# Half taps, a deeper ring, im2col in two parts, and a product of constants behind each first-layer step

**Profile.** How to read it: one execution, slowest core, us unless ns; L and a number is a source line. 1 busy time by engine, 2 the same in 40 slices (tenths; PEclk the granted TensorE clock), 3 DMA queues, 4 the chain that set the end, 5 groups by cost and what they waited for, 6 DMA issues and landing times.

```text
span 1220.9 us, 20665 instructions
## 1 busy us (share of the span) xinstructions
PE 1025.9 (84%) x7112; PEld 446.4 (37%) x7112; DVE 799.1 (65%) x1946; ACT 823.3 (67%) x1971; POOL 197.9 (16%) x277
## 2 busy tenths in 40 slices
PE   0665769997776689999898899999888999999498
PEld 0442323333333323334444333344444333344143
DVE  6547449998655389987554599967454899863001
ACT  0444669996665589996566699986666899833111
POOL 0004112225001112223110122210011222200000
PEclk9977769999676779999899899999999799999799
DMA  8993690000434970003231295013330500000500
GB/s 234 231 246 102 241 306 2 1 2 17 113 88 112 327 221 2 1 2 93 76 87 53 58 333 180 2 29 97 100 84 8 117 1 2 1 9 14 116 7 20
DMA packets 94470, 113.98 MB, mean 93 GB/s; under 512 B 8270, under 2 KB 80414, under 8 KB 94366
## 3 DMA queue, kind: packets, MB, share of 16 engines
q1 hardware_dynamic: 91984, 109.79, 33.2%
q10 hardware_dynamic: 2382, 2.88, 0.8%
HBM read 51.10 MB, written 48.11 MB: 81 GB/s over the span
## 4 chain that ended last, share of the span: by engine, by line
PE 28%; ACT 21%; issue 9%; DVE 4%; SPq 1%; DMA 1%; POOL 0%; DVEq 0%; ACTq 0%; POOLq 0%
ACT probs L645 17%; PE acc L947 15%; PE work L790 3%; PE acc L864 2%; PE acc L802 2%; PE acc L963 2%; PE work L823 2%; PE work L853 1%; ACT factor L650 1%; DVE probs L1219 1%; ACT rounded L621 1%; ACT probs L629 1%; DVE clipped L1169 1%; SPq L471 1%; DMA x_hv<-x 1%
## 5 line engine op out<-in xcount | busy, mean ns | idle before, releaser
L645 ACT ACTIVATE probs<-work,neg_max 128x448 f32<-128x448 f32 (+1 forms) x700 | 434.8, 650 | 14.2 <-DVE neg_max L1185 14.2
L1185 DVE TENSOR_REDUCE neg_max<-work 128x1 f32<-128x448 f32 (+1 forms) x700 | 393.4, 615 | 14.3 <-PE work L853 14.3
L864 PE MATMUL acc<-probs,clipped 128*64 128x448 f32 (+3 forms) x1600 | 335.9, 501 | 2.3 <-POOL clipped L589 2.2
L621 ACT ACTIVATE rounded<-work 128x784 int16<-128x784 f32 x288 | 232.7, 819 | 154.7 <-PE work L790 151.8
L853 PE MATMUL work<-k,q 96*64 96x448 bf16 x1372 | 252.1, 387 | 23.0 <-POOL k L575 10.4
L947 PE MATMUL acc<-x_hv,chosen 128*64 128x392 f32 x1280 | 247.8, 502 | 2.3 <-DMA x_hv<-x 2.3
L1169 DVE TENSOR_SCALAR clipped<-rounded 128x784 bf16<-128x784 int16 x288 | 133.7, 475 | 174.0 <-ACT rounded L621 172.2
L790 PE MATMUL work<-tiles,w_lhs 96*64 96x392 bf16 x1152 | 178.2, 389 | 73.5 <-DVE probs L1219 26.6
L853 PEld LDWEIGHTS work<-k,q 96*64 96x64 bf16 x1372 | 78.6, 110 | 290.3 <-ACT probs L645 270.5
L589 POOL TENSOR_TENSOR clipped<-v_bias,v_factor 128x256 f32<-128x256 f32 (+1 forms) x200 | 108.0, 561 | 363.2 <-DVE v_factor L1202 334.2
L645 ACT ACTIVATION_READ_ACCUMULATOR probs<-work,neg_max 128x1 f32 (+1 forms) x700 | 155.1, 222 | 0.0
(11 more groups left out here) (177 smaller groups left out, 633.8 us busy)
## 6 DMA issues: line engine op xcount, KB each, us to landing
tiles<-im2col SPq DMA_DIRECT2D x288, 152.2 KB, 2.7
im2col<-parts SPq DMA_DIRECT2D x27, 1218.0 KB, 17.5
x_hv<-x SPq DMA_DIRECT2D x32, 406.0 KB, 7.7
im2col<-parts SPq DMA_DIRECT2D x36, 304.5 KB, 8.7
out<-shared SPq DMA_DIRECT2D x32, 98.0 KB, 2.2
xf<-in_x SPq DMA_DIRECT2D x6, 406.0 KB, 16.4
x_hv<-in_L_conv_w ACTq DMA_DIRECT2D x1, 2304.0 KB, 11.5
xf<-in_x SPq DMA_DIRECT2D x4, 98.0 KB, 3.0
```

Of the source, the lines that this page charges most:

```text
L621: act.activation(rounded[:, n % RING], work[:, at:at + 2, 0:CH], ACT.Copy).then_inc(round_done, 1)
L645: act.activation(probs[0:rows, odd, u], work[0:rows, energy_bank(t % TURN, u), 0:KEYS], ACT.Exp, bias=neg_max[0:rows, odd, u:u + 1], accum ...
L864: mm = pe.matmul(acc[C * h:C * h + C, s, 0:n], v_scaled[0:rows, odd, u, :], probs[0:rows, odd, u, at:at + n], start=(t == 0), stop=(t == N ...
L1185: dve.tensor_reduce(neg_max[0:rows, t % 2, u:u + 1], work[0:rows, energy_bank(t % TURN, u), 0:KEYS], AX.X, ALU.max, negate=True).then_inc( ...
```

**Starting point.**

- median of 3 runs: 1220.1 us (1213.36 to 1229.3)
- the profiled execution: 1222.66 us, its span 1220.9 us, granted clock 0.907
- busy share of the span: PE 84%, PEld 37%, DVE 65%, ACT 67%, POOL 16%
- DMA: 113.98 MB, 93 GB/s over the span
- idle of PE ahead of L790, 0 to 176 us: 40.0 us, 25.9 of it put down to the DMA that fills the tiles
- idle of PE ahead of L790, 548 to 694 us (round 1): 8.0 us; a product of it takes 347 ns there

**Reference program.**

```python
x = _L0_conv_ref(x, ...)   # for every 16 of the 576 products of a 3x3 conv: psum = A @ sign(W); q = round(clip(psum/16, -16, 15));
                           # sum of the 36 q, wrapped to 8 bits, times 16 times scale per channel
x = _L1_conv_ref(x, ...)   # q, k (8 channels), v (64); softmax(q^T k) over all 3136 pixels; gamma * out + x
x = _L2_conv_ref(x, ...)   # depthwise 3x3, bn, relu, channels with max < 4.0 set to 0; 1x1, bn, relu, channels with max < 0.001 set to 0
x = _L3_conv_ref(x, ...)   # router over the pooled image takes 2 of 8 experts (3x3 conv 64->128, bn, silu, 1x1 to 64, bn)
                           # result: silu(bn(1x1 conv)) + gated experts + x
```

**Change tried.**

- The ring of rounded and clipped steps has 7 places where it had 4; rounded and clipped share their bytes, so a rounding waits for the sum 7 steps back. The two double PSUM banks remain (DEPTH 2).
- The 72 first-layer steps of a round are spread over 64 of the 80 blocks; their sums follow 3 to 6 blocks later (3 before).
- A depthwise tap, its relu and its maximum are done in two halves, each in a block of its own.
- Behind each first-layer step of the opening round and of round 0 stands a pair of products of constants (`keep_busy`), whose result nothing reads.
- The im2col of image 0 is written in two parts (four before), the second between tile loads; expert weights are loaded and turned later.
- The input of the experts of image 3 is copied to memory of its own, `front`, which the tiles of the first layer used before, during round 3; before, it was copied when the experts of image 2 had finished.

```diff
-RING = 4
+RING = 7
...
+    Plan(tuple(2 + 2 * k for k in range(2 * KK)), 38, 39, 42, (44, 46), 51, 53, 55, 57, 59),
+    Plan(tuple(2 + 4 * k // 3 for k in range(2 * KK)), 26, 27, 30, (32, 34), 47, 49, 51, 53, 55),
+    Plan(tuple(2 + 4 * k // 3 for k in range(2 * KK)), 26, 27, 30, (32, 34), 47, 49, 51, 53, 55),
+    Plan(tuple(1 + k // 2 for k in range(2 * KK)), 27, 28, 40, (43, 45), 52, 55, 57, 61, 62),
...
+def step_block(b, j):
+    if b < 0:
+        return j * 64 // STEPS
+    return (j - 2) * 64 // (STEPS - 2) if j >= 2 else -1
...
+def sum_block(b, j):
+    late = 6 if j % NPAIR == 0 else 5 if j < STEPS - 4 else 4 if j < STEPS - 2 else 3
+    return max([max(step_block(b, j), 0) + late] + ([sum_block(b, j - 1)] if j % NPAIR else []))
...
+DEPTH = {b: 2 for b in RINGS}
...
-        clipped = sb("clipped", [P, RING, 2, CH], BF16)
+        clipped = rounded[:].bitcast(BF16)
...
-        x3_h, x3_v = x3_hv[:, 0], x3_hv[:, 1]
+        x3_h, x3_v = [x3_hv[:, 0], front[:, 0]], [x3_hv[:, 1], front[:, 1]]
...
             def copy_x3(e):
                 sp.wait_ge(z_done, e * 2 + 2)
-                if e == 0:
-                    sp.wait_ge(pads_zeroed, 2)
-                else:
+                sp.wait_ge(pads_zeroed, 4 if e == B - 1 else 2)
+                if 0 < e < B - 1:
                     sp.wait_ge(conv_mm, e * NCONV)
...
-            for s in range(NSUB):
-                load_first(s)
+            load_first(0)
+            load_first(1)
             first_im2col(0)
             load_tiles(0, 0, 5)
-            first_im2col(1)
-            first_im2col(2)
-            load_tiles(0, 5, 10)
-            first_im2col(3)
+            first_im2col(1, 0, 2)
+            for l in range(5, 12):
+                load_tiles(0, l, l + 1)
+                first_im2col(1, l - 3, l - 2)
             load_x(1)
-            load_tiles(0, 10, LOADS)
+            load_tiles(0, 12, LOADS)
...
+            def keep_busy(b):
+                bank = W2_BANK if b < 0 else CONV_BANK
+                for half in range(2):
+                    pe.matmul(acc[C * half:C * half + C, bank, 0:CH], w0_lhs[:, 0, half, :],
+                              w0_lhs[:, 0:4].rearrange("r g h o -> r (g h o)")[:, 0:CH], start=True, stop=True)
...
                 for m in range(BLOCKS):
                     if ahead:
-                        sums(b, m)
-                        if m < STEPS and (b < 0 or m >= 2):
-                            main_step(b, m)
+                        for j in SUMS[b][m]:
+                            sum_step(b, j)
+                        for j in MAINS[b][m]:
+                            main_step(b, j)
+                            if e < 0:
+                                keep_busy(b)
...
-            def tap(b, k):
+            def tap(b, k, i):
                 y, x = divmod(k, 3)
-                src, w = x2_pad[:, y:y + HROWS, x:x + W], dw_w[:, k:k + 1]
+                r0, n = HROWS // 2 * i, HROWS // 2
+                src, w = x2_pad[:, y + r0:y + r0 + n, x:x + W], dw_w[:, k:k + 1]
```

More of the change, by code:

```diff
@@ L135, in ring_order @@
     for m in range(BLOCKS):
-        if ahead and m < STEPS and (b < 0 or m >= 2):
-            items.append(("main", m))
+        if ahead:
+            items += [("main", j) for j in MAINS[b][m]]
         if b >= 0 and m in PLANS[b].pw:
             items.append(("pw", PLANS[b].pw.index(m)))
[L140 to L143, removed]
+        if ahead and m in QK_AT[b]:
+            items.append(("qk", QK_AT[b][m]))
+        if ahead and m in V_AT[b]:
+            items.append(("v", V_AT[b][m]))
     return items
@@ L274, in build @@
         edges_zeroed, pads_zeroed = sem("edges_zeroed"), sem("pads_zeroed")
-        x_first, im_first = [sem(f"x_first{s}") for s in range(NSUB)], [sem(f"im_first{s}") for s in range(NSUB)]
+        x_first, im_first = [sem(f"x_first{s}") for s in range(2)], [sem(f"im_first{s}") for s in range(2)]
         first_split, first_parts = sem("first_split"), sem("first_parts")
@@ L355, in build, with ring_banks, ring_free @@
         NLOADS = len(loads)
[L358 to L367, removed]
+        def ring_banks(b, kind, i):
+            k = RINGS[b].index((kind, i)) % DEPTH[b]
+            return (work[:, 2 * k:2 * k + 2] if k < 2 else acc[:, CONV_BANK:CONV_BANK + 2])[:, :, 0:CH]
+        def ring_free(b, kind, i):
+            at = RINGS[b].index((kind, i)) - DEPTH[b]
+            if at < 0:
                 return
-            before, k = RINGS[b][at - 2]
+            before, k = RINGS[b][at]
             if before == "main":
@@ L379, in slot_free, with v_bank @@
                 nc.tensor.wait_ge(v_done, NSUB * (b + 1) + k + 1)
+        def v_bank(b, s):
+            k = RINGS[b].index(("v", s)) % DEPTH[b]
+            return work[:, 2 * k] if k < 2 else acc[:, CONV_BANK]
         def energy_bank(place, u):
@@ L422, in load_x, with first_im2col @@
                 sp.dma_start(xf[C:P, 0:HIN - 1, :].rearrange("c y x -> c (y x)"), img[:, HW - (HIN - 1) * W:]).then_inc(x_in, 16)
-            def first_im2col(s):
+            def first_im2col(s, lo=0, hi=KK):
                 sp.wait_ge(first_parts, s + 1)
-                for k in range(KK):
-                    at = (k // 3) * PITCH + k % 3 + SUB * s
-                    sp.dma_start(im_by_tap[0][k][:, :, SUB * s:SUB * s + SUB], parts[:, :, at:at + SUB]).then_inc(im_first[s], 16)
+                for k in range(lo, hi):
+                    at = (k // 3) * PITCH + k % 3 + 2 * SUB * s
+                    sp.dma_start(im_by_tap[0][k][:, :, 2 * SUB * s:2 * SUB * s + 2 * SUB], parts[:, :, at:at + 2 * SUB])\
+                      .then_inc(im_first[s], 16)
             def im2col(n):
@@ L462, in copy_x3 @@
                 sp.wait_ge(z_done, e * 2 + 2)
-                if e == 0:
-                    sp.wait_ge(pads_zeroed, 2)
-                else:
+                sp.wait_ge(pads_zeroed, 4 if e == B - 1 else 2)
+                if 0 < e < B - 1:
                     sp.wait_ge(conv_mm, e * NCONV)
-                for dst, at, off, copied in ((x3_h, 0, 0, x3_h_in), (x3_h, C, 1, x3_h_in),
-                                             (x3_v, 0, 0, x3_v_in), (x3_v, C, PITCH, x3_v_in)):
+                i = e // (B - 1)
+                for dst, at, off, copied in ((x3_h[i], 0, 0, x3_h_in), (x3_h[i], C, 1, x3_h_in),
+                                             (x3_v[i], 0, 0, x3_v_in), (x3_v[i], C, PITCH, x3_v_in)):
                     for h in range(2):
@@ L508, in _ @@
                     store(b - 1, 1)
+                if b == B - 1:
+                    copy_x3(b)
                 if b < B - 1:
@@ L553, in split @@
                 if n == 1:
-                    for s in range(NSUB):
+                    for s in range(2):
                         pool.wait_ge(im_first[s], 16 * KK)
@@ L651, in tile, with y_relu @@
                                scale=-1.0).then_inc(factor_done, 1)
[L653 to L657, removed]
+            def y_relu(b, i):
+                act.wait_ge(tap_done, b * 2 * KK + 2 * KK - 1 + i)
+                half = dw_y[:, HROWS // 2 * i:HROWS // 2 * i + HROWS // 2]
+                act.activation(half, half, ACT.Relu, bias=bn_bias[:, 0:1], scale=bn_scale[:, 0:1]).then_inc(y_done, 1)
             def z_relu(b, i):
-                at = slot(b, "pw", i)
                 act.wait_ge(pw_mm, b * 2 + i + 1)
                 act.activation(x3[:, b % 2, 2 * ROWS * i:2 * ROWS * i + 2 * ROWS, 1:1 + W].rearrange("p (s r) x -> p s r x", s=2),
-                               work_px[:, at:at + 2], ACT.Relu, bias=bn_bias[:, 1:2], scale=bn_scale[:, 1:2],
+                               ring_banks(b, "pw", i).rearrange("p s (r x) -> p s r x", x=W), ACT.Relu,
+                               bias=bn_bias[:, 1:2], scale=bn_scale[:, 1:2],
                                accum_out=stat[:, b % 2, 10 + i:11 + i]).then_inc(z_done, 1)
@@ L696, in image_round @@
                 for m in range(BLOCKS):
-                    if ahead and m < STEPS and (b < 0 or m >= 2):
-                        round_step(b, m)
+                    for j in MAINS[b][m] if ahead else ():
+                        round_step(b, j)
                     if e >= 0 and m % NBLK == 0 and m > 0:
@@ L710, in image_round @@
                         act.activation(bn_r[:], bn_v[:], ACT.Sqrt).then_inc(root_done, 1)
[L711 to L714, removed]
+                    if ahead and m - 1 in QK_AT[b]:
+                        second_part(b, QK_AT[b][m - 1])
+                    if ahead and m in QK_AT[b]:
+                        first_part(b, QK_AT[b][m])
                 if e >= 0:
@@ L760, in setup @@
                           for e in range(E)])
-                if m >= 8 and m % 2 == 0 and m < 8 + 2 * E:
-                    e = (m - 8) // 2
+                if m >= W1_AT and m % 2 == 0 and m < W1_AT + 2 * E:
+                    e = (m - W1_AT) // 2
                     if e == 0:
@@ L822, in qk_step @@
                     for half in range(2):
```

(43 more changed lines are left out.)

181 lines of the change are left out of this document (86 added, 95 removed).

**Effect.** Change in run time: -5.1%.

The changed kernel takes 1159.84 us (median of 3 runs, 1156.85 to 1160.87), the kernel before 1220.1 us: a ratio of 0.9494, with a 95% interval of 0.9391 to 0.9598. The span of the profiled execution is 1159.1 us (before 1220.9), its granted clock 0.964 (before 0.907).

A forecast was written before the change was run, and what follows sets the result against it. TensorE, waiting or at low clock in four places, was taken as the limit, not ScalarE or VectorE. Savings of 20 (end), 20 (round 0), 12 (opening) and 12 (rounds 1 and 2) made 64 us: 1156 us, range 1120 to 1188.

The forecast's parts named there:

- The end: Last experts' input copy: with its own memory it falls under image 2's experts, removing about 20 us of TensorE standing still.
- Round 0: First round after attention: higher clock from constants, less their cost, plus fewer waits, about 20 us off.
- the net 8: Round 0: clock saves about 20 us on 83 us and 6 on q and k products; 72 constant pairs cost 18 us.
- the deeper ring and half taps take perhaps 12 us of the waits: Round 0: waits of first-layer and summing products, 17.5 and 15.2 us, mostly for VectorE, fall by perhaps 12 us.
- The opening round: DMA-fed start: two im2col parts start some 10 us later, but tiles keep coming and clock rises, about 12 us off.
- fewer waits give 6 us each: Rounds 1 and 2, mostly TensorE work: fewer waits take 6 us off each.
- The strongest other way: Whole kernel: clock stays low, constants cost 64 us, late start 10, only the end's 20 return: 1274 us; slower given 0.04.

**Why the prediction came out right in total, and where it missed.**

1156 us were predicted with a range of 1120 to 1188; it took 1159.84 us. The change was forecast to take off 64 us and took off 60. The measured gain has three seats: the opening round (19.6 us), round 0 (24.3 us) and the end (19.7 us). The main causes: in round 0, the new pace (72 first-layer steps in 64 blocks, sums five or six blocks behind their step), with which the sums wait less for VectorE and which, with the products of constants, brings a clock of 0.92 where it was 0.71; at the end, the early copy; in the opening round, the im2col in two parts with tile loads between them. Undoing one alone cost 16.4 us at the end for the copy, 11.6 us in the opening round for the two parts and 7.8 us in round 0 for the pace; with whole taps the pace is worth 20.2 us there.

**The end: 20 us forecast, 19.7 measured.** Right. With the copy made to wait for image 2's experts again, 16.4 us came back. The other 3.3 us are most likely the order of the queue: in the kernel before, the copy also stood behind stores that waited for the last results, and was issued 2.5 us after the last product had ended, in the experiment 1.6 us before.

**Round 0: about 20 us forecast, 24.3 measured, by other means.** The prediction gave the constants 26 us of clock less 18 us of their own, net 8. The net was about right, its terms were not: without them the changed kernel lost 5.0 us in this round, and added to the kernel before they gave 6.6 us. But the constants were busy 26.0 us and not 18 (the 0.25 us a pair stood on no row; it was 0.37 us), TensorE's busy time did not fall by the net 8 us (81.4 us without them, 80.7 with them), and most of the gain was idle time, 32.9 to 28.6 us.

The step "the deeper ring and half taps take perhaps 12 us of the waits" failed in its means. One after the other, round 0 went from 133.6 us to 127.0 with the constants, 125.4 with the ring of 7 and the new places of the other work, 117.1 with half taps, and 109.3 with the new pace. So at the old pace ring and half taps are worth 9.9 us, close to the forecast, but the pace, which the prediction left out, does the same job: with it and whole taps round 0 took 105.2 us, and half taps add nothing. Without either it took 125.4 us and the sums waited 13.7 us, against 6.3 us with the new pace alone. The prediction also counted only the waits and gave all of the clock to the constants; in fact 14.8 of the pace's 20.2 us came through TensorE's busy time, at a clock of 0.97 where it was 0.84. Whether the later sums or the denser steps do it was not run apart.

The Trainium skill, "TensorE: Matmul & The Clock Gate", section "A second HAM failure mode: psum-queue depth-cycling", describes a kernel whose short idle times between groups of products made the clock go back and forth. The trace here agrees: no wait of TensorE in round 0 of the kernel before was longer than 3.3 us except one of 4.9 us at its end, and its mean clock of 0.71 lies between the two levels.

**The opening round: about 12 us forecast, 19.6 measured.** The mechanism was right and its size was not. The first step was to come 10 us later and came 3.1 us later (31.54 to 34.67 us). With four parts again TensorE stood 21.0 us without tiles and the round grew by 11.6 us. Between 35 and 57 us the DMA moved 323 GB/s with two parts and 266 GB/s with four. The constants gave 8.1 us in the kernel before, but only 2.4 us once the tiles came in time. Along this path the sum closes: 176.5 us, 168.4 with the constants, 168.5 with the later weights, the ring and the new pace besides, 156.9 with two parts. The price of the new pace here is 3.1 us (153.8 us with the old one), so by this sum the later expert weights and the rest of the change gave about as much; that was not run alone.

**Rounds 1 and 2: 12 us off forecast, 3.1 us more measured.** This step, "fewer waits give 6 us each", failed in sign. The cause is the pace. In the ten rounds with experts that were profiled with the new pace (five kernels) they took 134.0 to 138.5 us, mean 137.1; in the four with the old pace and the rest of the change, 130.6 to 133.2 us, mean 132.2. In the kernel before, with and without the constants, which leave these rounds alone, the four took 132.1 to 140.1 us, mean 135.9 us. The rest of the change thus gave 3.7 us a round of the 6 forecast, and the new pace took 4.9 us back. Of what the 5 us consist is only partly seen: in round 1 TensorE was idle 17.5 us with the new pace and 15.1 with the old (138.3 less 120.8, 133.1 less 118.0), and busy 2.8 us longer; which wait costs it, and which half of the pace, was not isolated.

**The strongest other way, 1274 us with a clock that stays low,** was off in its premise: the constants raised the clock of round 0 from 0.71 to 0.85 in the kernel before and from 0.78 to 0.92 in the changed one. Even at 0.78, without them, the changed kernel took 1168 us.

The total was close because errors cancelled: 11.9 us better than forecast in the opening round and round 0, 15.1 us worse in rounds 1 and 2. What the new pace gives to round 0 it takes from the opening round and from rounds 1 and 2: with the old pace and half taps the kernel took 1155.83 us, with the old pace and whole taps 1157.93 us, against 1159.84 us as changed. Neither is shown to be faster than the changed kernel, as the intervals of the ratios overlap (0.9445 to 0.9542 and 0.9424 to 0.9504 against 0.9391 to 0.9598).

**What to carry to other kernels.**

Where TensorE waits a little at every step and its clock is below full, a reordering that shortens the waits can count twice, once as idle time and again in the busy time of everything else: here 5.4 and 14.8 us in one round. A product of constants also raises the clock but spends most of what it wins, here 5 to 7 us net in a round of 110 to 130 us with some 26 us of busy time spent. One order of the work can be right in a round with room and wrong in one that TensorE fills, so a pace is to be judged stretch by stretch: here a pace that gave 8 us in one round and took 5, 5 and 3 us in three others left the total about where it was. Two measures against the same wait do not add up: each alone took 8 and 20 us off the round, both together 16. Before a last stage, give its input a buffer of its own, and look at what stands ahead of its copy in the same queue.

**What was not expected of the hardware.**

A clip of VectorE, 0.36 to 0.37 us by itself, took 2.6 us, seven times as long, while GpSimd split the next image. The timeline of VectorE in the opening round after (L1199 is the clip, L1176 and L1177 copies out of PSUM):

```profile
80.85 2.60 DVE L1199 TENSOR_SCALAR rounded<-rounded 128x784 bf16<-128x784 int16 x1
83.37 0.68 DVE L1176 COPY table<-acc 128x512 f32<-128x512 f32 x1
83.97 0.27 DVE L1177 COPY table<-acc 64x128 f32<-64x128 f32 x1
84.17 4.29 DVE L1199 TENSOR_SCALAR rounded<-rounded 128x784 bf16<-128x784 int16 x2
...
97.78 0.37 DVE L1199 TENSOR_SCALAR rounded<-rounded 128x784 bf16<-128x784 int16 x1 [1.32 <-ACT rounded L650]
```

and that of GpSimd at the same time:

```profile
79.96 3.26 POOL L596 TENSOR_TENSOR xf<-xf,parts 128x1680 f32<-128x1680 f32 x1
83.29 1.60 POOL L590 CAST parts<-xf 128x1680 bf16<-128x1680 f32 x1
84.97 3.27 POOL L596 TENSOR_TENSOR xf<-xf,parts 128x1680 f32<-128x1680 f32 x1
```

The clip that began at 80.85 us ended at 83.45, when the subtraction of GpSimd had ended (83.22 us), and the pair that began at 84.17 ended at 88.46, after the second one (88.24 us); the copies out of PSUM between them, beside a cast of GpSimd, kept their usual times. The Trainium skill, "SBUF — State Buffer", section "Terms", says that VectorE and GpSimd take one pair of SBUF ports in turn, each for a whole instruction, and the one that comes second is held up entirely; these rows agree. The change did not touch this; in the kernel before, a pair of clips took 4.97 us beside the same work of GpSimd.

The second surprise is how far time and clock come apart with the constants: the clock of round 0 was 0.78 without them and 0.92 with them, and TensorE's busy time 81.4 and 80.7 us.
